# The square of y in the second attention: ScalarE from the accumulator in place of GpSimd from the copy

## The diff under test

The multiplication of the copy by itself on GpSimd goes. In its place ScalarE runs a second activation over the same PSUM bank, Square with the scale 0.5 of the copy, right behind the copy, into the same buffer of squares. There ScalarE waits until GpSimd has split the previous square, a wait that GpSimd made before. GpSimd no longer waits for the copy but for the square.

```diff
     def gpsimd(pool):
         def result_parts(q):
-            pool.wait_ge(s_result, q + 1)
-            y = results[q % 2]
-            if q:
-                pool.wait_ge(s_ylo, q)
-            nc.gpsimd.tensor_tensor(y_square[:], y, y, ALU.mult).then_inc(s_ysq, 1)
             pool.wait_ge(s_ysq, q + 1)
             if q:
                 pool.wait_ge(s_mean, q)
...
             nc.scalar.activation(results[q % 2], banks[c][:, :], ACT.Copy, scale=0.5).then_inc(s_result, 1)
+            if q:
+                act.wait_ge(s_ylo, q)
+            nc.scalar.activation(y_square[:], banks[c][:, :], ACT.Square, scale=0.5).then_inc(s_ysq, 1)
```

## What the kernel has to compute

```python
A_qk = jnp.einsum('bhnd,bhmd->bhnm', taylor_exp(q), taylor_exp(k))   # 16 heads
A_qk = jnp.tril(A_qk)
y = jnp.einsum('bhnm,bhme->bhne', A_qk, v)                           # 64 wide
rms = jax.lax.rsqrt(jnp.mean(y * y, axis=-1, keepdims=True) + RMS_EPS)
y = y * rms * g_weight
out = y.transpose(0, 2, 1, 3).reshape(b, l, NUM_HEADS * HEAD_DIM) @ Wo.T
```

## Where the time went without the edit

| what | before |
|---|---|
| median of 3 runs | 857.01 us (856.72 to 857.94) |
| the profiled execution | 858.24 us, span 855.7 us |
| TensorE matmul busy | 801.1 us (94%) |
| VectorE busy | 660.2 us (77%) |
| ScalarE busy | 590.0 us (69%) |
| GpSimd busy | 297.8 us (35%) |
| square of y, GpSimd (L1723) | 32 times, median 1080 ns |
| high part (L1727), low part (L1729) | 32 times each, medians 1543 and 1276 ns |
| copy of y, ScalarE (L1896) | 32 times, median 597 ns |

### One profiled run, no edit

The page is one execution under the profiler, slowest core; times in us unless marked ns, Lnnn a source line. Parts: engine busy times, 40 slices in busy tenths (PEclk is TensorE's granted clock), DMA queues, the critical chain, the costliest instruction groups (busy, mean ns, idle before and its releaser), DMA issues.

```text
span 855.7 us, 15757 instructions
## 1 busy us (share of the span) xinstructions
PE 801.1 (94%) x5578; PEld 312.4 (37%) x5578; DVE 660.2 (77%) x1099; ACT 590.0 (69%) x1073; POOL 297.8 (35%) x337
## 2 busy tenths in 40 slices
PE   5799999999999999979998789999999999999897
PEld 2112222232222222336665423233236422322496
DVE  5999999989999999535358597878784689778543
ACT  4059999989999999755665467767863586677522
POOL 2014123513000220655252674634542364336300
PEclk9569999999999999989999899999999999999999
DMA  2301313300224000023421475500310073000001
GB/s 62 43 1 27 57 39 63 58 2 6 34 50 163 30 2 2 11 84 86 127 79 47 102 106 68 74 0 22 93 36 1 6 97 47 1 1 2 0 2 49
DMA packets 44556, 38.13 MB, mean 45 GB/s; under 512 B 6208, under 2 KB 43008, under 8 KB 44416
## 3 DMA queue, kind: packets, MB, share of 16 engines
q1 hardware_dynamic: 41928, 32.47, 18.8%
q0 software_dynamic: 2048, 4.20, 1.9%
q10 hardware_dynamic: 504, 0.46, 0.4%
HBM read 14.50 MB, written 9.18 MB: 28 GB/s over the span
## 4 chain that ended last, share of the span: by engine, by line
PE 35%; DVE 12%; issue 4%; ACT 4%; POOL 1%; DMA 0%; ACTq 0%; DVEq 0%; POOLq 0%
PE bank L1811 11%; PE pair L1793 5%; PE bank L1832 3%; PE pair L1491 3%; DVE probs L1959 3%; ACT probs L1887 3%; PE bank L573 2%; PE pair L2075 2%; PE bank L1824 2%; DVE probs L1954 2%; PE bank L1507 2%; PE bank L2089 1%; DVE x L423 1%; PE bank L492 1%; DVE xn L107 1%
## 5 line engine op out<-in xcount | busy, mean ns | idle before, releaser
L1177 DVE TENSOR_REDUCE tops<-pair 128x1 f32<-128x1024 f32 x256 | 295.7, 1216 | 17.2 <-PE pair L856 14.3
L1072 ACT ACTIVATE probs<-bank 128x512 f32<-128x512 f32 x512 | 275.7, 595 | 33.8 <-PE bank L879 29.4
L1887 ACT ACTIVATE probs<-pair 128x1024 f32<-128x1024 f32 x192 | 152.1, 807 | 76.3 <-PE pair L1793 75.1
L888 PE MATMUL bank<-probs,v_op 128*32 128x256 f32 x2048 | 164.7, 394 | 5.1 <-ACT work L1085 5.1
L856 PE MATMUL pair<-k_op,first_arena 56*128 56x512 bf16 x480 | 149.5, 393 | 3.9 <-DVE tops L1177 2.3
L879 PE MATMUL bank<-first_arena,k_op 59*128 59x512 bf16 x480 | 148.0, 382 | 0.0
L1959 DVE TENSOR_SCALAR probs<-probs 128x1024 f32<-128x1024 f32 (+3 forms) x160 | 113.7, 719 | 24.6 <-ACT probs L1887 24.1
L1811 PE MATMUL bank<-probs,xnT 128*64 128x512 f32 (+3 forms) x512 | 118.5, 541 | 3.9 <-DVE probs L1959 3.7
L1954 DVE SCALAR_TENSOR_TENSOR probs<-probs,tri 128x256 f32<-128x256 f32 x128 | 74.4, 581 | 28.5 <-ACT probs L1887 27.2
L1723 POOL TENSOR_TENSOR square_sb<-work 128x512 f32<-128x512 f32 x32 | 37.2, 1163 | 128.7 <-ACT work L1896 128.6
L888 PEld LDWEIGHTS bank<-probs,v_op 128*32 128x32 f32 x2048 | 40.5, 108 | 110.2 <-ACT probs L1072 72.2
(11 more groups left out here) (220 smaller groups left out, 1024.8 us busy)
## 6 DMA issues: line engine op xcount, KB each, us to landing
second_arena<-parts SPq DMA_DIRECT2D x48, 128.0 KB, 4.3
first_arena<-parts SPq DMA_DIRECT2D x36, 96.0 KB, 3.2
first_arena<-parts SPq DMA_DIRECT2D x49, 64.0 KB
sorted_y<-work SPq DMA_DIRECT2D x46, 64.0 KB
first_arena<-parts SPq DMA_DIRECT2D x36, 32.0 KB, 2.0
first_arena<-early SPq DMA_DIRECT2D x12, 96.0 KB, 6.3
x<-x_in SPq DMA_DIRECT2D x4, 256.0 KB, 3.5
gate_up_sb<-gate_w SPq DMA_DIRECT2D x8, 128.0 KB, 4.2
```

The lines of the kernel that those rows point to most:

```text
L888: mm = nc.tensor.matmul(banks[2][32 * h:32 * h + 32, cols], v_op[:, tile, :], probs[:, 2 * (kt % 2) + h // 2, h % 2, cols], start=(kt == 0 ...
L1072: nc.scalar.activation(probs[:, 2 * (kt % 2) + h // 2, h % 2, :], bank[:, :], ACT.Exp, scale=SCALE0 / COPIES0).then_inc(s_exp, 1)
L1177: nc.vector.tensor_reduce(tops[:, u, t, h:h + 1], pair_banks[turn % 2][:, :, :], axis=AX.XY, op=ALU.max).then_inc(s_red, 1)
L1887: nc.scalar.activation(probs[:, i % 4, :, q0:CH], pair_banks[i % 2][:, :, q0:CH], ACT.Square, bias=1.0, scale=0.25).then_inc(s_square, 1)
```

## Forecast, written ahead of the run

The prediction took TensorE to bound the second attention. To 857.0 us it added 1.1 us within the pairs and 0.6 us at the end, and subtracted 1.3 us for VectorE's relief: 857.4 us, range 854.0 to 861.0.

## Measured

Run time went down by 0.76%.

The changed kernel takes 850.34 us (median, 847.81 to 855.88), the kernel before, beside it, 857.99 us (854.53 to 861.72). The ratio is 0.9924, with a 95% interval of 0.9906 to 0.9942: 0.76% faster, or about 6.5 us (the medians themselves are 7.65 us apart). The profiled execution took 853.76 us, with a span of 851.3 us.

The account below looks back on a forecast made before the run.

Parts of the forecast that it names:

- That TensorE is the bound: Second attention: TensorE busy 49.40 us of 50, ScalarE 34.73, GpSimd 24.71, so only TensorE's waits could change the time.
- the stretch chosen: The 50 us of the second attention, 550 to 600 us, in which TensorE had only 0.6 us of idle to win back.
- The price of ScalarE's passes: 32 added passes, some 19 us, mostly in ScalarE's gaps: 16 x 0.07 = 1.1 us within pairs, about 0.6 us at the end.
- The end: End of the attention: nothing hides the pass before the feed-forward's first matmul, adding about 0.6 us.
- That the new wait is free: ScalarE's wait on GpSimd's lower part should cost nothing, since that part also starts about half a microsecond earlier.
- The relief of VectorE: VectorE is disturbed less by GpSimd, in the second attention; the gain was taken as 1.3 us.
- The way in which the time could come out faster: VectorE's relief ends its waits for most of the attention: some 4 us back, about 854 us; faster by over 0.2%: 0.23.
- The pair of durations: VectorE's 128x1024 addition: 1.14 us beside a busy GpSimd, 0.68 us beside an idle one, taken as sign of the relief.
- TensorE's queue of sums: Within pairs, queued sums absorb most of the 0.14 and 0.02 us pushes; half the first was put on the path.

## Review

### Why the prediction was wrong

The main cause of the outcome: GpSimd's multiplication of y held up VectorE, which adds 1 to the squared scores and masks them, and TensorE waited for these weights and for operands that VectorE makes. When the multiplication went, VectorE was busy 27.3 us less with the same instructions (660.2 to 632.9 us). Between the fourth and the last of the 32 copies of y that ScalarE makes, TensorE's idle time fell from 8.9 to 4.5 us and the time from 273.36 to 268.2 us, most of the 6.5 us by which the kernel got faster. With the multiplication kept on GpSimd beside ScalarE's new square, the stretch took 273.34 us again and the kernel 857.45 us. With it put behind the split of the square into its high and low part, where it delays nothing in the chain of y, the kernel took 860.66 us, no faster than the kernel before beside it (859.13). With GpSimd left idle for a while instead, so that the split behind every second copy came almost as late as before (4.95 against 5.03 us), 3.4 of the 5.1 us stayed.

- **That TensorE is the bound** was right as an average, but one stretch was made to speak for all. It was said that TensorE had 0.6 us of idle time to win in 50 us, perhaps 4 to 5 us in 300. From 700 to 750 us alone it stood idle for 3.5 us before and 0.9 us after, and the six 50 us stretches from 500 to 800 us, busy 45.80, 49.40, 49.07, 47.63, 46.51 and 49.65 us, had 11.9 us of idle in all. Only the last had less than the stretch chosen.
- **The price of ScalarE's passes** was put at 1.1 us within the pairs and 0.6 us at the end. A kernel without the added passes was 1.23 us shorter in the stretch and 0.49 us at the end. Both sizes were about right, the first by luck: each pass was to push the square of the fifth item by 0.14 us because only 0.46 us of gap stood there, but in 6 of 15 pairs the gap was 0.77 or 0.78 us, and over all 15 that square came only 0.03 us later after the copy than before. Where the 1.23 us arise was not found.
- **The end** was to cost 0.6 us net, and cost 0.16 us: the pass added 0.49 us, but VectorE's normalisation fell from 1.09 to 0.75 us. Before, it began 0.07 us into GpSimd's high part of the split (802.54 against 802.47 us), and in the changed kernel 1.19 us into it (798.19 against 797.00 us). The prediction had no such term.
- **That the new wait is free** was right: no gap for it shows on ScalarE, and the split starts 0.7 us earlier than before (1.17 against 1.88 us after the start of the second chunk's copies).
- **The relief of VectorE** is the step that failed. Its cause was named, but its size was put at 1.3 us, out of 4 to 5 us that the quiet stretch seemed to leave, and no reason was given for taking so little. In the stretch between the copies the removal brought 5.1 us net of ScalarE's price, so some 6.3 us gross (5.1 + 1.2, an estimate). 3.4 us net of it stayed when the split was delayed again; the rest is relief and latency together. The way in which the time could come out faster, at about 854 us with some 4 us from this mechanism, was given a chance of 0.23; it is the one that came, and it went further.
- **The pair of durations** behind the relief, 1.14 us beside a busy GpSimd and 0.68 us beside an idle one for the addition over 1024 columns, was read for the wrong instruction. That addition was held by the subtraction of the split, which stayed on GpSimd, and such additions were held 19 times before and 25 times after. The relief came mainly at the masked operations: 34 were held before, 12 after.
- The two durations were also read as a slowdown, where they are a stop. Nearly every operation of VectorE that began during a two-input operation of GpSimd ended 0.15 to 0.56 us after that one's end, by its kind, so a 0.29 us addition took 1.12 us. Such a stop cost single operations up to 1.1 us (1.51 instead of 0.42), and TensorE's queue of sums, which was to absorb small delays, did not cover all of them.
- **Latency**, the earlier split and matmul of the mean, was not in the sum as a gain. With the split delayed and GpSimd idle, 1.65 of the 5.1 us were lost again. How much of that is latency and how much the moved subtraction meeting other operations stays open.

### What to carry to other kernels

When work is to leave GpSimd, list the VectorE operations that begin during exactly the instructions that leave, and compare each with the same shape elsewhere; that excess is what can come back, and it lies in instructions that the change does not touch. What other instructions of GpSimd hold stays, or grows: here the additions that the split held. Then add up the bound engine's idle time over all stretches, the crowded ones first: here the quiet stretch had 0.6 us in 50, the crowded one 3.5 us. An extra pass on an engine with short gaps in the right places, here ScalarE at 69%, cost about 1.7 us for 19 us of work.

### What the runs showed that was not expected

GpSimd's two kinds of operation treat VectorE differently. Its two-input multiplications and subtractions held VectorE to their end; during its one-input multiplication (about 1.5 us) VectorE's 256-column additions took 0.62 us on average (23 of them, 0.29 us alone), 19 of them ended 0.46 to 1.15 us before it, and GpSimd's own operation stretched, up to 2.0 us.

The granted clock can cost as much as the change brings. In the first trace of the changed kernel TensorE stood still for 2.34 us up to 507.11 us, and from 506.75 to 516.99 us the granted clock was at its lower level, 1.2 GHz. Row of the changed kernel's first trace, then of its second:

```profile
508.00:516.00 8.00, 8.00 (x26) 2.45 (x26) 4.51 (x9) 4.42 (x7) 1.21 (x1) 0.50 0.48 72
```

```profile
508.00:516.00 8.00, 8.00 (x42) 2.63 (x40) 7.63 (x12) 7.74 (x13) 6.00 (x5) 1.00 0.45 70
```

From the second to the fourth copy the first took 24.18 us, the second 17.99 us, and the kernel before, which had a gap of 2.77 us there and the lower clock for 3.4 us, 22.07 us. A gap does not always bring the lower clock: the kernel with the multiplication behind the split had one of 2.02 us at the same place and kept the full clock there. The two traces of the changed kernel also reached their first copy 2.06 us apart, the other way round (492.08 and 494.14 us), so the loss of 6.2 us is more than the 3.2 us between the spans of the same kernel. In the kernel with the multiplication behind the split the clock fell elsewhere, to 0.63 and 0.79 on average over 8 us (540 to 548 and 728 to 736 us).
